# Closing a fused graph-and-expert layer: the last results moved to ScalarE and GpSimd

### Which function is being tuned?

```python
def reference(x, adj, ...):
    x = x + gnn(layernorm(x), adj)          # (adj @ x / deg, x) @ weight + bias
    return x + ffn(layernorm(x)[None])[0]

# ffn, with top_i and top_w the two experts chosen from the mean token
h = gelu(einsum('nd,edf->enf', xf, W1) + b1, approximate=False)
y = einsum('enf,efd->end', h, W2) + b2
out = einsum('ne,end->nd', w_dense, y)
out = (out + x - mu) * rsqrt(var + 1e-5) * gamma + beta     # over the 128 features
```

### What was edited?

Three halves, (6, 0), (6, 1) and (7, 0), have their results made by ScalarE (the scaling) and GpSimd (the residual); before it was one, (6, 1). VectorE emits only (7, 1) among the last four. For the halves (7, 0) and (7, 1) VectorE adds eps (`add_eps`), and GpSimd only raises to the power. The half (7, 1) is added up and counted tile by tile: its second tile's product goes to another PSUM bank, and VectorE's addition and statistics are one instruction per tile, with the centring of (7, 0) between them. GpSimd's program order at the end is: power of (7, 0), residual of (6, 1), power of (7, 1), residual of (7, 0). The stores keep their order.

```diff
--- before.py
+++ after.py
@@ -126,6 +126,7 @@
         p_turn = [bank[4], bank[5]]
         p_col, p_logit, p_b1 = bank[7][:, 0:1], bank[6][:, 0:E], bank[7][:, P:P + E * NC]
         p_wr_mean, p_x2_turned, p_share = bank[7][:, 2 * P:2 * P + E], bank[1][:, 0:P], bank[2][:, 0:E]
+        p_y_last = bank[0][:, 0:P]
         p_y = [[bank[4 + 2 * s + h][:, 0:2 * P] for h in range(2)] for s in range(2)]
 
         def p_lin(t, part):
@@ -214,6 +215,7 @@
         result_done = sem("result_done")
         pool_result_done = sem("pool_result_done")
         scaled_3 = sem("scaled_3")
+        eps3_added = sem("eps3_added")
         stored = [[sem(f"stored{s}_{h}") for h in range(2)] for s in range(2)]
 
         x_q = x.rearrange("(q h b a e) f -> h q a b (e f)", q=Q, h=2, a=L, e=E8)
@@ -249,10 +251,10 @@
             for p in range(2 * NF):
                 s, h = p // 2 % 2, p % 2
                 for t in range(2):
-                    if p == 2 * NF - 3:
-                        sp.wait_ge(pool_result_done, t + 1)
+                    if 2 * NF - 4 <= p < 2 * NF - 1:
+                        sp.wait_ge(pool_result_done, 2 * (p - 2 * NF + 4) + t + 1)
                     else:
-                        sp.wait_ge(result_done, 2 * p + t + 1 - (2 if p > 2 * NF - 3 else 0))
+                        sp.wait_ge(result_done, 2 * p + t + 1 - (6 if p == 2 * NF - 1 else 0))
                     sp.dma_start(out_t[(2 * p + t) // E8, (2 * p + t) % E8], result[s][h][:, t, :]).then_inc(stored[s][h], 16)
             for s in range(2):
                 for h in range(2):
@@ -321,13 +323,14 @@
                     act.activation(hid[f % 2][k][:, part], bank[k][:, part], ACT.Gelu,
                                    bias=b1_sel[:, k // NC, k % NC:k % NC + 1]).then_inc(gelu_done, 1)
 
-            f = NF - 2
-            act.wait_ge(rstd3_done, 2 * NF - 2)
-            act.wait_ge(centred_done, TC * NF - TC)
-            act.wait_ge(stored[f % 2][1], f // 2 * 32)
-            for t in range(2):
-                act.activation(result[f % 2][1][:, t, :], centred[1][:, t, :], ACT.Copy, scale=rstd3[1][:, t:t + 1])\
-                   .then_inc(scaled_3, 1)
+            for p in range(2 * NF - 4, 2 * NF - 1):
+                f, h = p // 2, p % 2
+                act.wait_ge(rstd3_done, p + 1)
+                act.wait_ge(centred_done, 2 * p + 2)
+                act.wait_ge(stored[f % 2][h], f // 2 * 32)
+                for t in range(2):
+                    act.activation(result[f % 2][h][:, t, :], centred[h][:, t, :], ACT.Copy, scale=rstd3[h][:, t:t + 1])\
+                       .then_inc(scaled_3, 1)
 
         @block.gpsimd
         def _(pool):
@@ -439,19 +442,26 @@
             add_beta(0)
             skips(1)
             add_beta(1)
-            for f in range(NF):
+            def add_residual(p):
+                f, h = p // 2, p % 2
+                for t in range(2):
+                    pool.wait_ge(scaled_3, 2 * (p - 2 * NF + 4) + t + 1)
+                    pool.tensor_tensor(result[f % 2][h][:, t, :], result[f % 2][h][:, t, :],
+                                       x_res[:, f * TC + 2 * h + t, :], ALU.add).then_inc(pool_result_done, 1)
+
+            for f in range(NF - 1):
                 for h in range(2):
                     rstds(2 * f + h, h)
-                    if f == NF - 2 and h == 1:
-                        for t in range(2):
-                            pool.wait_ge(scaled_3, t + 1)
-                            pool.tensor_tensor(result[f % 2][h][:, t, :], result[f % 2][h][:, t, :],
-                                               x_res[:, f * TC + 2 + t, :], ALU.add)\
-                                .then_inc(pool_result_done, 1)
+                    if f == NF - 2 and h == 0:
+                        add_residual(2 * f)
                 if f + 2 < NF:
                     pool.wait_ge(ysum_done, 2 * f + 2)
                     skips(f + 2)
                     add_beta(f + 2)
+            for h in range(2):
+                pool.wait_ge(eps3_added, h + 1)
+                pool.tensor_tensor(rstd3[h][:, :], var3[h][:, :], neg_half[:, 0:2], ALU.pow).then_inc(rstd3_done, 1)
+                add_residual(2 * NF - 3 + h)
 
         @block.vector
         def _(dve):
@@ -723,27 +733,48 @@
                 for t in range(2):
                     dve.bn_aggr(mv3[h][:, t, :], bn6c[h][:, t, :]).then_inc(stats3_done, 1)
 
-            for f in range(NF):
+            for f in range(NF - 1):
                 for h in range(2):
                     before = (f, 0) if h == 1 else (f - 1, 1)
-                    near_end = (f, h) in ((NF - 1, 0), (NF - 1, 1))
                     add_up(f, h)
                     statistics(f, h)
-                    if (f >= 1 or h == 1) and not near_end:
+                    emitted = (f >= 1 or h == 1) and before != (NF - 2, 0)
+                    if emitted:
                         emit(*before, 0)
                     dve.wait_ge(bn3_done, f * 4 + 2 * h + 2)
-                    if (f >= 1 or h == 1) and not near_end:
+                    if emitted:
                         emit(*before, 1)
-                    if (f, h) == (NF - 1, 1):
-                        dve.wait_ge(pool_result_done, 2)
                     aggregates(f, h)
-                    if (f, h) == (NF - 1, 1):
-                        emit(f, 0, 0)
                     centre(f, h)
-                    if (f, h) == (NF - 1, 1):
-                        emit(f, 0, 1)
-            emit(NF - 1, 1, 0)
-            emit(NF - 1, 1, 1)
+
+            def add_eps(h):
+                dve.wait_ge(stats3_done, T - 2 + 2 * h)
+                dve.tensor_scalar(var3[h][:, :], mv3[h][:, :, 1], EPS, None, ALU.add).then_inc(eps3_added, 1)
+
+            f = NF - 1
+            add_up(f, 0)
+            statistics(f, 0)
+            dve.wait_ge(rstd3_done, 2 * NF - 3)
+            dve.wait_ge(bn3_done, T - 2)
+            aggregates(f, 0)
+            add_eps(0)
+            for t in range(2):
+                dve.wait_ge(y_mm_done, T - 1 + t)
+                dve.tensor_tensor(ysum[1][:, t, :], (p_y[f % 2][1][:, 0:D], p_y_last)[t], skip[f % 2][:, 2 + t, :], ALU.add)\
+                   .then_inc(ysum_done, 1)
+                if t == 0:
+                    dve.wait_ge(scaled_3, 2)
+                    centre(f, 0)
+                dve.wait_ge(ysum_done, 2 * NF + t)
+                dve.bn_stats(bn6c[1][:, t, :], ysum[1][:, t, :]).then_inc(bn3_done, 1)
+            dve.wait_ge(rstd3_done, 2 * NF - 2)
+            dve.wait_ge(bn3_done, T)
+            aggregates(f, 1)
+            add_eps(1)
+            dve.wait_ge(scaled_3, 4)
+            centre(f, 1)
+            emit(f, 1, 0)
+            emit(f, 1, 1)
 
         @block.tensor
         def _(pe):
@@ -884,7 +915,7 @@
                 pe.wait_ge(gelu_done, HC * f + HC * (h + 1) if f == NF - 1 else HC * f + HC)
                 for t in range(2 * h, 2 * h + 2):
                     for k in range(HC):
-                        mm = pe.matmul(p_y[s][h][:, t % 2 * P:t % 2 * P + P], hid[s][k][:, t * P:t * P + P],
+                        mm = pe.matmul(p_y_last if t == TC - 1 and f == NF - 1 else p_y[s][h][:, t % 2 * P:t % 2 * P + P], hid[s][k][:, t * P:t * P + P],
                                        w2_sel[:, k, :], start=(k == 0), stop=(k == HC - 1))
                     mm.then_inc(y_mm_done, 1)
```

### What does the profiler show before the change?

How to read it: one execution, slowest core, us unless ns; L and a number is a source line. 1 busy time by engine, 2 the same in 40 slices (tenths; PEclk the granted TensorE clock), 3 DMA queues, 4 the chain that set the end, 5 groups by cost and what they waited for, 6 DMA issues and landing times.

```text
span 239.1 us, 4598 instructions
## 1 busy us (share of the span) xinstructions
PE 204.2 (85%) x1562; PEld 175.3 (73%) x1562; DVE 167.9 (70%) x635; ACT 45.8 (19%) x101; POOL 163.1 (68%) x302
## 2 busy tenths in 40 slices
PE   1378874999999999999996788888989999999960
PEld 0356753788888888888885666666777999999960
DVE  0399999056776967867546566579557599988892
ACT  2125662000001010010100100010119333444320
POOL 7899999999778786886899611213103977776661
PEclk9999998599999999999999999999999999999996
DMA  7999999999999999999999999999986011111112
GB/s 169 260 109 106 106 104 106 106 105 107 105 105 106 105 106 105 108 105 105 106 105 106 105 105 104 106 100 99 66 270 190 3 34 48 44 44 36 44 52 59
DMA packets 28935, 24.23 MB, mean 101 GB/s; under 512 B 5088, under 2 KB 27760, under 8 KB 28912
## 3 DMA queue, kind: packets, MB, share of 16 engines
q0 software_dynamic: 21312, 16.79, 76.9%
q1 hardware_dynamic: 7008, 5.98, 8.5%
q10 hardware_dynamic: 592, 1.18, 1.7%
HBM read 72.17 MB, written 2.10 MB: 311 GB/s over the span
## 4 chain that ended last, share of the span: by engine, by line
DMA 35%; PE 34%; DVE 17%; POOL 6%; issue 4%; DVEq 1%; ACTq 0%; POOLq 0%; ACT 0%
DMA adj_home<-in_adj_dram 31%; PE bank L801 15%; PE bank L887 10%; POOL adj_home L343 4%; DVE y_parts L516 4%; DMA x_res<-in_x_dram 3%; DVE x_res L518 3%; PE bank L857 3%; DVE turned_home L495 3%; PE bank L858 3%; PE bank L860 2%; DVE bn L460 2%; DVE adj_home L718 1%; POOL rstd L398 1%; DVE mv L463 1%
## 5 line engine op out<-in xcount | busy, mean ns | idle before, releaser
L801 PE MATMUL bank<-y_parts,turned_home 128*128 128x257 f16 x1024 | 122.2, 278 | 12.8 <-DVE turned_home L495 9.3
L801 PEld LDWEIGHTS bank<-y_parts,turned_home 128*128 128x128 fp8e4 x1024 | 100.8, 99 | 31.2 <-issue 10.2
L347 POOL DMA_DIRECT2D adj_home<-in_adj_dram x116 | 63.9, 557 | 1.0 <-POOLq L922 0.9
L495 DVE STREAM_TRANSPOSE turned_home<-adj_home 128x256 uint32<-128x256 uint32 x128 | 48.8, 418 | 21.1 <-DMA adj_home<-in_adj_dram 20.9
L396 POOL TENSOR_TENSOR var<-mv,eps_const 128x1 f32<-128x1 f32 x31 | 5.8, 189 | 42.1 <-DVE mv L546 42.1
L887 PEld LDWEIGHTS bank<-adj_home,turned_home 128*128 128x128 f32 x256 | 30.4, 192 | 0.9
L887 PE MATMUL bank<-adj_home,turned_home 128*128 128x128 f32 x256 | 30.7, 275 | 0.0
L283 ACT ACTIVATE xn_hi<-bank 128x512 fp32r<-128x512 f32 x7 | 4.2, 598 | 127.0 <-PE bank L789 127.0
L313 ACT ACTIVATE turned_home<-bank,b_sel 128x512 f32<-128x512 f32 x28 | 18.6, 688 | 20.1 <-PE bank L860 19.7
L771 PE MATMUL bank<-wg,xs 128*128 128x256 f32 x64 | 18.1, 431 | 4.5 <-DVE x_res L518 3.0
L771 PEld LDWEIGHTS bank<-wg,xs 128*128 128x128 f32 x64 | 13.1, 216 | 8.1 <-issue 3.2
(11 more groups left out here) (124 smaller groups left out, 230.8 us busy)
## 6 DMA issues: line engine op xcount, KB each, us to landing
adj_home<-in_adj_dram POOLq DMA_DIRECT2D x116, 128.0 KB, 24.8
out_dram<-adj_home SPq DMA_DIRECT2D x32, 64.0 KB
x_res<-in_x_dram SPq DMA_DIRECT2D x4, 256.0 KB, 6.0
x_res<-in_x_dram ACTq DMA_DIRECT2D x4, 256.0 KB, 9.1
adj_home<-in_adj_dram POOLq DMA_DIRECT2D x16, 64.0 KB, 42.2
adj_home<-in_L_ffn_W_dram SPq DMA_DIRECT2D x1, 1024.0 KB, 5.6
adj_home<-in_adj_dram POOLq DMA_DIRECT2D x16, 32.0 KB, 40.1
adj_home<-in_L_ffn_b_dram SPq DMA_DIRECT2D x1, 512.0 KB, 8.9
```

The lines of the kernel that those rows point to most:

```text
L347: pool.dma_start(adj_8[s][L * q:L * q + L, :, :], adj_v[i // E8, i % E8, q]).then_inc(adj_in[s], 16)
L495: dve.transpose(adj_t[i % TURNS][:, c // P:(c + QP) // P, :, :].rearrange("p w r e -> p w (r e)").bitcast(U32) .rearrange("p w (m c) -> p ...
L801: mm = pe.matmul(p_agg[i % 4], adj_t[i % TURNS][:, t // E4, :, t % E4], y_parts[:, t, :], start=(t == 0), stop=(t == T - 1))
```

### What were the times without the change?

| what | value |
|---|---|
| time, median of 3 runs (lowest to highest) | 241.93 us (241.45 to 242.21) |
| the profiled execution's own time, and its span | 240.91 us, 239.1 us |
| TensorE busy | 204.2 us (85%) |
| VectorE busy | 167.9 us (70%) |
| GpSimd busy | 163.1 us (68%) |
| ScalarE busy | 45.8 us (19%) |

### What was predicted before the run?

The end was taken as a VectorE, GpSimd and SyncE chain closed by the store queue: last power about 0.3 us earlier, but last store's start 0.6 us later, hence 242.5 us, range 241.7 to 243.1 us.

### Did it help?

Change in run time: +0.43%.

The changed kernel takes 243.03 us (median of 20 runs, 241.82 to 244.09) against 242.01 us for the kernel before (20 runs, 240.94 to 243.36). The ratio is 1.0043 with a 95% interval of 1.0026 to 1.0060, so the loss is about 1.0 us.

A forecast was written before the change was run, and what follows sets the result against it.

The forecast's parts named there:

- The forecast of a longer end: Whole kernel: 242.5 us, a lengthening inside 0.3%; chances 0.08 faster, 0.55 the same, 0.37 slower.
- All four last stores queue behind the first: SyncE's end: stores wait for GpSimd's additions; first ready near 234.35 us, last starts near 235.95 against 235.3, 0.6 us later.
- The last power should end about 0.3 us earlier: GpSimd's last power, after VectorE's savings and extra work: to end near 233.85 us instead of 234.18.
- Taking the results of (6, 0) off VectorE: VectorE loses 0.60 us of work; about 0.45 us counts, as (7, 0) then meets TensorE's product at about 229.4.
- The extra eps and the two extra small instructions: On VectorE, from eps and the split half: added work put at 0.3 us together.
- Eps on VectorE: Takes about 0.15 us out of the 0.33 us between the start of GpSimd's eps and its power.
- one result of (7, 0): Kernel before: only this and two results of (7, 1) were said to come after the last power.
- GpSimd's and VectorE's additions side by side: GpSimd's additions and VectorE's work slow each other on both occasions, giving 243.0 us; slower by over 0.3% had chance 0.37.

### Why the direction was right and the reason only in part

**The main cause.** The change has GpSimd add the residual of the half (7, 0) behind its last power (its last raising to -1/2), 0.91 us of work, and two things that end the kernel then both come later by about as much.
- GpSimd itself: in none of the ten profiles did the span end sooner than about 4.9 us after GpSimd's last instruction, since its end-of-program drain takes that long. That instruction ended 6.73 us after the start of TensorE's last products before and 7.68 us after the change, 0.95 us later.
- The stores that queue behind these additions: SyncE's wait for them ended 11.45 us after the same start before and 12.33 us after, 0.88 us later.

The span ended 0.98 us later. That GpSimd's end alone is enough is shown: two powers that nobody reads, put at the end of its program in the kernel before, cost 1.2 us (242.93 against 241.73 us) though no store waited for them. For the stores it is read from the traces alone, where they came level with GpSimd's drain in both kernels; no run made them later by themselves. With the results of (7, 0) given back to VectorE and all else of the change kept, the kernel took 242.10 us against 241.84 for the one before, a ratio of 1.0010 (0.9990 to 1.0030). In that run's trace the span still ended 0.43 us later than before, with the stores last, so a part of the loss may belong to the rest of the change; the times can't resolve it.

**The forecast of a longer end** was right in its sign. It put the time at 242.5 us, 0.6 us over before and inside 0.3%, with a range up to 243.1 us. Measured were 243.03 us, inside the range, but 0.43% over before (0.26% to 0.60%).

**"All four last stores queue behind the first" as what sets the end** was half of the truth, and the part left out was GpSimd's own end. The stores do bunch up as forecast, with issues of 0.53 us, and they land later. But when the last four stores of the changed kernel wrote half their columns, SyncE was through with them 1.1 us earlier and the time stayed at 242.89 us; the same cut on the kernel before gave 241.69 against 241.73 us. The prediction followed the work to the last store and left out that an engine without any further result to make can still end last. That both ends moved by nearly the same amount is luck: a sum over the stores alone came out with the right sign and a fair size. The chain of waits and the timeline don't name GpSimd's end; the DRAIN rows of the sequencers do, as does SyncE's wait of 1.3 us at the common end once its stores were short.

Relieving GpSimd alone gives back its time only as far as the stores allow. With (7, 0) by VectorE, or with its residual ahead of the last power, the span ended 5.20 and 5.27 us after GpSimd's last instruction and not 4.9, and there the stores were last.

**"The last power should end about 0.3 us earlier"** was mis-sized: it ended 0.06 us later (6.79 against 6.73 us). That is most of why the forecast loss was too small: the start of the last store was to come 0.65 us later and came 1.08 us later (8.93 against 7.85 us). The rows of the kernel before on which the following rests (L709 is the centring, L724 the aggregations):

```profile
229.30 0.66 DVE L709 SCALAR_TENSOR_TENSOR adj_home<-adj_home,mv,gamma_all 128x128 f32<-128x128 f32 x2
...
230.84 0.25 DVE L724 BATCH_NORM_AGGREGATE mv<-bn6c 128x2 f32<-128x6 f32 x2
231.13 0.81 DVE L709 SCALAR_TENSOR_TENSOR adj_home<-adj_home,mv,gamma_all 128x128 f32<-128x128 f32 x2
...
232.83 0.25 DVE L724 BATCH_NORM_AGGREGATE mv<-bn6c 128x2 f32<-128x6 f32 x2
```

- Taking the results of (6, 0) off VectorE was to bring its next addition 0.45 us forward; it brought 0.26 us (2.17 against 2.43 us after the start of the products). GpSimd's additions for (6, 0) ran beside the centring of (6, 1), which took 0.81 us for two tiles in place of 0.66. The kernel before shows the same 0.81 us where GpSimd's additions ran beside the centring of (7, 0).
- From there to the start of the last power it took 3.88 us in place of 3.61. A stall of 0.20 us between the two aggregations of (7, 0), absent before, is in every variant of the changed kernel; the pair took 0.56 us (231.48 to 232.04) in place of 0.25, which is more than all of the difference. What causes it stays open; with the half (7, 1) taken as a whole again it was still there, and the stretch took 3.82 us.
- The extra eps and the two extra small instructions were put at 0.3 us and cost nothing in sum: from the end of this pair to the end of the last aggregation it was 1.99 us before (231.09 to 233.08) and 2.00 us after (232.04 to 234.04). The centring of (7, 0) in between took 0.60 us in place of 0.81.
- Eps on VectorE did what was forecast, about 0.15 us: from the end of the last aggregation to the start of the power it was 0.41 us before (233.08 to 233.49) and 0.28 us after (234.04 to 234.32).

The prediction also counts one result of (7, 0) in the kernel before as coming after the last power; VectorE started it at 233.80 us, beside that power, which ended at 234.18. This changes nothing in its sum.

**GpSimd's and VectorE's additions side by side** were named as the way to a larger loss, of 243.0 us. VectorE was slower beside them: its last two results took 0.99 us beside GpSimd's additions, and 0.61 us when these came ahead of the power. But at the end this did not count: its last result was ready at 236.09 us, and the last two stores started only at 236.66 and 237.2 us, behind the queue. What counted was the 0.15 us at the centring of (6, 1). That the time fell on 243.0 us is therefore luck.

### What carries over to other kernels?

GpSimd's last instruction counts against the end of the kernel even if nothing waits for its result. Look at what each sequencer does after its last instruction, and put the last work on an engine that ends quickly: here that is VectorE, whose DRAIN row ends with its work (235.3 + 0.83 = 236.1 us in the changed kernel, where its last result ends at 236.09), and GpSimd should be done first. When two ends lie within 0.2 us of each other in a trace, lengthen one alone and shorten the other alone before saying which one sets the time, and expect little from relieving only one of them.

### What did the runs show of the hardware that was not expected?

- GpSimd's end-of-program drain ended about 4.7 us after its last instruction in every one of the ten profiles, whatever that instruction was (a power or an addition) and whatever the stores did. SyncE's drain took 13 ns. Why GpSimd's takes so long was not found.
- A store's rate followed the number of quarters of 32 partitions in its layout, not its bytes: 87 GB/s and a DMA share of 0.29 with four, 43 GB/s and 0.14 with two, while the load of the adjacency matrix shows a share of 1.12 (60 to 100 us). This agrees with the Trainium skill, page DMA: Bandwidth & Descriptors, section "Why a DMA increments its semaphore by 16 and not by 1", which says that the slowest dimension of the access decides on how many of the 16 engines a transfer runs.
- In some profiles TensorE's granted clock fell for a few us to its lower level of 1.2 GHz (in the changed kernel 0.68 over 176 to 178 us, 0.50 over 178 to 180, 0.97 over 180 to 182). Until about 177.2 us TensorE had the routing's small products with waits between them, and from 177.48 to 181.25 the 21 products that only keep it busy ("warming products"). In the profiles with that drop the clock was 0.83 over 174 to 184 us and the last products started at 228.27 to 229.16 us; without it, at 227.45 to 228.24. It came in the kernel before with unread powers as well, and not in the changed kernel with (7, 0) by VectorE, and the kernel before with half the columns stored, without the drop, started its last products at 228.24 us, as late as the changed kernel. So nothing ties the 0.82 us between the first two profiles to the change. A window of the changed kernel with (7, 0) by VectorE, and one of the changed kernel:

```profile
174.00:184.00 10.00, 9.19 (x63) 7.48 (x62) 6.43 (x30) 4.73 (x11) 2.48 (x4) 1.00 0.90 275
```

```profile
174.00:184.00 10.00, 9.39 (x55) 7.42 (x54) 6.61 (x30) 4.48 (x11) 2.48 (x4) 0.83 0.84 265
```
